# Windowed attention and a mixture of experts on one core: the weighted values of a step in one pack of passes

## The edit

In TensorE's list of a slot, the 16 passes of the second half's weighted values (quarters 2 and 3) move from behind the second maxima's scores to right behind the 16 passes of the first half. Neither the passes nor any wait is changed; the gate's matmul and the second maxima's scores now come behind all 32 passes.

```diff
                 if out_t is not None:
-                    weighted_values(out_t, 0)
-                    weighted_values(out_t, 1)
+                    for quarter in range(4):
+                        weighted_values(out_t, quarter)
                 if has(s, 3, STEPS + 2):
                     gate_logits(later(t, -3))
                 if has(s, -1, STEPS - 2):
                     max_scores(later(t, 1), 1)
-                if out_t is not None:
-                    weighted_values(out_t, 2)
-                    weighted_values(out_t, 3)
                 if has(s, 0, STEPS - 1):
                     shifted_scores(t, 1)
```

## The program it belongs to

```python
qkv = einsum('bsi,oi->bso', x, w_qkv)                  # q, k, v: 16 heads x 8
scores = einsum('bhqd,bhkd->bhqk', q, k) / sqrt(8)
allowed = (j <= i) & (i - j < 64)
attn = softmax(where(allowed, scores, -inf))
ctx = einsum('bhqk,bhkd->bhqd', attn, v)               # the weighted values
x = layernorm(x + ctx @ w_out.T + b_out)
logits = x @ gate_w + gate_b                           # the gate: top 2 of 8 experts, softmax of the two
z = (x @ w1[e] + b1[e]) * (x @ w2[e] + b2[e])
y[e] = silu(z @ wg[e] + bg[e]) @ w3[e] + b3[e]
x = layernorm(x + sum over the two experts of weight * y[e])
```

## The kernel as it stood

| | before |
|---|---|
| median of 3 runs | 316.34 us (314.67 to 318.48) |
| profiled execution | 316.29 us |
| its span in the profile | 314.5 us |
| TensorE matmuls busy | 248.0 us, 79% of the span |
| VectorE busy | 213.8 us, 68% |
| ScalarE busy | 147.4 us, 47% |
| GpSimd busy | 168.0 us, 53% |
| granted TensorE clock, mean | 0.927 |
| DMA moved | 36.51 MB, 116 GB/s on average |
| weighted values (L1398), 512 passes | 21.4 us busy on TensorE |

### One profiled run, no edit

One profiled execution on the slowest core, in us unless ns is written; L12 is line 12 of the kernel. 1 busy time (PEld: TensorE's weight loads), 2 busy tenths in 40 slices (PEclk: granted clock), 3 DMA queues, 4 the chain that ended last, 5 costly groups with the idle time before them and its releaser, 6 DMA issues.

```text
span 314.5 us, 7965 instructions
## 1 busy us (share of the span) xinstructions
PE 248.0 (79%) x1888; PEld 176.9 (56%) x1888; DVE 213.8 (68%) x713; ACT 147.4 (47%) x395; POOL 168.0 (53%) x306
## 2 busy tenths in 40 slices
PE   2386989989799899987388969699999999996000
PEld 1144767767577676666255645467767667664000
DVE  5576486878767879857937766377678777674091
ACT  3636576767655868425016724143443344342043
POOL 6757022666655566765745774335455545546151
PEclk9998899999979999979969989799999999999655
DMA  4544345478676868684230112301111111100522
GB/s 123 173 139 142 103 127 135 133 194 255 178 246 165 270 178 256 173 269 157 93 76 4 43 34 84 79 26 46 42 52 42 42 38 50 38 29 7 182 119 100
DMA packets 33989, 36.51 MB, mean 116 GB/s; under 512 B 4972, under 2 KB 30062, under 8 KB 33824
## 3 DMA queue, kind: packets, MB, share of 16 engines
q1 hardware_dynamic: 30864, 29.69, 32.8%
q0 software_dynamic: 2336, 4.37, 4.3%
q10 hardware_dynamic: 752, 2.03, 1.8%
HBM read 25.48 MB, written 11.05 MB: 116 GB/s over the span
## 4 chain that ended last, share of the span: by engine, by line
PE 55%; DVE 14%; SPq 9%; issue 7%; DMA 7%; ACT 4%; POOL 2%; DVEq 0%; POOLq 0%; ACTq 0%
PE bank L1553 9%; PE bank L1525 9%; PE bank L1516 6%; PE bank L1398 4%; PE bank L1378 4%; SPq L413 3%; PE bank L1348 3%; PE bank L1384 3%; PE bank L1548 3%; PE bank L1541 2%; PE bank L1407 2%; DMA expert_out<-probs,tile_x 2%; DMA w_up<-expert_out 2%; PE bank L1331 2%; PE bank L1323 1%
## 5 line engine op out<-in xcount | busy, mean ns | idle before, releaser
L717 POOL DMA_INDIRECT expert_out<-probs,tile_x x39 | 39.0, 1001 | 52.1 <-DVE probs L1250 47.1
L815 ACT ACTIVATE probs<-bank 128x512 f32<-128x512 f32 x64 | 35.8, 593 | 32.0 <-PE bank L1384 32.0
L1255 DVE TENSOR_TENSOR w_rows<-bank,b_up 128x512 f32<-128x512 f32 x39 | 26.9, 691 | 30.0 <-PE bank L1553 29.9
L668 POOL DMA_INDIRECT routed<-rows,place x32 | 33.3, 1042 | 21.8 <-issue 16.3
L1553 PE MATMUL bank<-w_up,x_unit 128*128 x78 | 43.2, 638 | 0.0
L1525 PE MATMUL bank<-w_gate,x_all 128*128 x156 | 40.8, 384 | 1.0 <-DVE v_aug L1244 1.0
L1516 PEld LDWEIGHTS bank<-w_down,xT 128*128 128x128 f32 x156 | 20.6, 191 | 31.4 <-issue 31.4
L882 ACT COPY x_unit<-bank 128x128 f32<-128x128 f32 x39 | 10.3, 264 | 58.3 <-PE bank L1533 58.3
L956 DVE TENSOR_REDUCE top<-bank 128x4 f32<-128x384 f32 x64 | 33.7, 549 | 5.5 <-PE bank L1356 4.3
L1378 PE MATMUL bank<-q_stack,k_stack 128*128 128x256 f32 x128 | 32.0, 332 | 5.0 <-issue 2.8
L1348 PE MATMUL bank<-k_slots,q_quarters 128*128 128x384 f32 x64 | 26.9, 459 | 5.9 <-ACT k_slots L800 3.5
(11 more groups left out here) (184 smaller groups left out, 529.7 us busy)
## 6 DMA issues: line engine op xcount, KB each, us to landing
k_stack<-k_scratch SPq DMA_DIRECT2D x28, 160.0 KB
q_stack<-q_scratch SPq DMA_DIRECT2D x62, 64.0 KB
tile_x<-routed SPq DMA_DIRECT2D x39, 65.0 KB, 1.9
k_scratch<-k_parts SPq DMA_DIRECT2D x7, 320.0 KB, 2.6
q_scratch<-q_parts SPq DMA_DIRECT2D x8, 256.0 KB, 2.7
w_up<-in_L_ffn_w_dram SPq DMA_DIRECT2D x16, 128.0 KB
w_gate<-in_L_ffn_wg_dram SPq DMA_DIRECT2D x8, 256.0 KB
b_up<-in_L_ffn_b_dram SPq DMA_DIRECT2D x2, 1024.0 KB
```

Source lines behind the costliest of these rows:

```text
L668: eng.indirect_dma_start(routed, bass.IndirectOffsetOnAxis(ap=place[i][:, k:k + 1], axis=0), rows[i][:, k, :], None, bounds_check=SPARE + ...
L717: eng.indirect_dma_start(expert_out, bass.IndirectOffsetOnAxis(ap=tile_x[i][:, P:P + 1].bitcast(I32), axis=0), y[i][:, :], None, bounds_ch ...
L815: eng.activation(probs[t[1] % 2][a][:, 512 * h:512 * h + 512], t_bank[h][:, :], ACT.Exp).then_inc(probs_ready, 1)
L1255: eng.tensor_tensor(up[:, :, :].rearrange("p a n -> p (a n)"), up_bank[:, :], of_expert(b_up, e[0]), ALU.add).then_inc(up_ready, 1)
```

## Forecast, written ahead of the run

Until about 87 us waits in SyncE's queue, ending on a key load, bound the kernel; then mostly TensorE. Of eight steps four keep 0.3 us, 1.2 us off 316.3: 315.1 us, range 312.0 to 318.5 us.

## Measured

Slower: a run takes 0.93% more time than it did.

| | before | after |
|---|---|---|
| median, 12 runs each | 316.2 us (314.33 to 320.79) | 318.82 us (314.6 to 322.24) |
| median, a later session | 318.51 us (19 runs) | 318.85 us (10 runs) |
| profiled execution, its span | 316.29, 314.5 us | 319.16, 316.8 us |
| mean granted TensorE clock of that execution | 0.927 | 0.917 |

The ratio is 1.0093 with a 95% interval of 1.0052 to 1.0135, and 1.0038 (0.9992 to 1.0084) in the later session: slower by 0.9% in the first, and by 0.4% in the later one, whose interval still holds no change. 0.4% less was forecast, and both medians lie above the range that was given. Ratios and averages here use the runs within 1.5% of the fastest of their kernel.

What follows compares the result with a forecast made beforehand.

Steps and rivals of the forecast that it cites:

- The saved switch between wide and narrow passes: TensorE, attention stage: one pack of 32 saves one entry and exit of the narrow passes, estimated 0.3 us each step.
- The odd steps: Attention steps where VectorE would end near 117.1 us and TensorE arrive about 116.95 us: nearly nothing of 0.3 us kept.
- The even steps: Attention steps where the values' matmuls stand between: most of 0.3 us kept in each.
- The forecast sum: Attention stage: four steps of 0.3 us, 1.2 us less; experts' stage unchanged; 316.3 - 1.2 = 315.1 us.
- The count of eight steps: From about 87 us the chain lies mostly on TensorE and passes the output projection eight more times: eight steps can gain.
- the load of 4.15 us: Load of the stacked keys ending SyncE's chain until about 87 us; shorter TensorE steps buy nothing there.
- TensorE's slack of 0.55 us: Between VectorE's split of the maxima (116.70 us) and TensorE's transposition (117.25 us); claimed to turn into a wait.
- The strongest way to end slower: VectorE lacks slack in even steps too: 8 x 0.4 = 3.2 us lost, 319.5 us; slower by over 1% given 0.14.

## Afterwards

### Why the prediction was wrong

The main cause of the measured outcome is time at TensorE's low clock: with the gate's matmul behind all 32 passes, VectorE gets the logits later, TensorE waits for VectorE's results, and with these new idle times, beside waits for loads that were there already, TensorE is at its low clock for longer. On the chip where both kernels ran, the changed one spent 52.5 us of a run at the low clock, the kernel before 47.1 us. At 0.2 to 0.5 us for each (the slopes among the runs of the kernel before), these 5.4 us cost 1.1 to 2.7 us; the spans differ there by 0.5 us on average, and the medians of the first session by 2.6 us. In a profile of the changed kernel that kept the full clock through eight steps these took 62.68 us; in one that was at the low clock twice among them, 65.86 us; in the kernel before, once at the low clock, 64.59 us. With 12 useless matmuls put into the new waits of each odd step, the time at the low clock fell from 52.5 to 43.5 us and the time from 318.85 to 315.85 us on the same chip, while VectorE waited for the logits as long as before. With the gate's matmul put back ahead of the pack, the kernel took 317.1 us beside 317.69 us for the kernel before (ratio 1.001, 0.9952 to 1.0068).

- The saved switch between wide and narrow passes, estimated at 0.3 us in each step: right. The step's work from the first narrow pass to the shifted scores fell from 2.17 to 1.86 us, though the pack of 32 took 1.01 us where 0.95 us were expected. The page "TensorEngine Tiling (Array Packing)" of the Trainium skill, section Key Properties, states that a change of the tiling mode drains TensorE; the trace agrees, with 0.20 us idle between a pack's last weight load and that of the next wide matmul.
- The odd steps (those that form the queries of later tokens), forecast to keep nearly nothing because VectorE would end its split of the maxima after TensorE arrives at their transposition: right. The transposition kept 0.06 of 0.31 us.
- The even steps (those that form keys and values), forecast to keep most of 0.3 us, because the values' matmuls stand between VectorE's work and TensorE's wait for it: wrong where no load is late. In the step at 108 us of the changed kernel the transposition came 0.34 us earlier against the first narrow pass, but the ranks of the tokens among the experts, which come next on TensorE, then waited 0.18 us for VectorE's picked experts. The next maxima's scores began 4.36 us behind that pass, where it was 4.34 us, and the next output projection 6.21 us behind it, as before. Two steps took 15.34 us after 15.37 us.
- The forecast sum, four steps of 0.3 us, 1.2 us less, thus rests on even steps that kept nothing. What the change takes off beside the clock is uncertain: 0.5 us of loss on one chip less 1.1 to 2.7 us of clock leaves 0.6 to 2.2 us of gain, of which the traces do not show the place. The count of eight steps, from 87 us on, also left out that the chain of waits lies on TensorE between 47.9 and 52.7 us, with both packs of a step in it.
- The step that failed is the one that priced a wait at its own length: TensorE's slack of 0.55 us ahead of the transposition was said to turn into a wait, and the sum went on as if TensorE came out of it at the same speed. The mean granted clock of 0.927 and its three falls in the attention stage lay open in the profile of before, one of them, from 87.7 us, right behind the load of 4.15 us that the prediction quoted. No term of the sum was about the clock.
- The strongest way to end slower was said to be VectorE having no slack in the even steps either, 0.4 us in each of eight steps, 319.5 us. That size came near the measured 318.82 us by chance: VectorE had no slack there, but two steps took no longer. That way exists, but takes a gate that is later still: with the second maxima ahead of the pack and the gate alone behind it the kernel took 322.85 us, 6 us longer in what is left of the span without half of the time at the low clock, and with no clear change of that time.

The clock also decided the one order that did shorten the steps. With the second maxima and the gate ahead of the pack, two steps took 14.60 us and the span without half of the time at the low clock was 2.9 us shorter; but TensorE then stood idle for 1.64 us ahead of one step's shifted scores, the low time was 51.2 us (42.7 us before on that chip), and the kernel took 318.49 us beside 317.69 us.

What is not settled: how large the loss is (0.9% in one session; 0.4%, within the noise, in the other), since the kernel's runs spread by 2%; what a us at the low clock costs; and how much of the extra low time comes from the new waits alone, since the filling also took away low time that the kernel before has, and the kernel before was not filled at the same places. With both kernels filled elsewhere, ahead of the shifted scores and the projections, they stayed 2.0 us apart, of which the clock covers half at most.

### What to carry to other kernels

Before saving work on TensorE in a stage where it also waits for loads or for another engine, look at the granted clock in the windows around those waits: a saving that becomes a wait can cost more than it was worth, as it did here. When several pieces on an engine are moved together, ask which of them feeds the longest list on another engine (here the gate's small matmul of 0.24 us) and keep that one early. Compare mean granted clock and time over many runs before a difference of 1% is put down to the length of a path.

### What the runs showed of the hardware that was not expected

The clock fell behind idle times none of which was long: 0.26, 0.20 and 0.92 us ahead of the fall at 55.9 us in the first profile of the changed kernel. In its second profile the idle times at the same places were 0.27, 0.20 and 0.57 us, and the clock stayed up: the falls of one and the same program differ from run to run. The page "TensorE: Matmul & The Clock Gate" of the Trainium skill, section "A second HAM failure mode: psum-queue depth-cycling", tells of a kernel in which frequent short idle times between groups of matmuls make the clock go back and forth; the fall at 55.9 us agrees with that.

Useless matmuls paid for themselves in the kernel before as well: 20 of them in every even step, ahead of waits for loads and for VectorE, took it from 316.61 to 313.46 us (ratio 0.9931, 0.9885 to 0.9977), with the mean granted clock up from 0.925 to 0.938 over all runs.
